# A windowed-attention, Mamba and mixture-of-experts kernel: order of the middle, first-step copies and a few shares of work moved

### What is the reference?

```python
def _mamba(x, in_proj_w, conv_w, conv_b, x_proj_w, dt_proj_w, dt_proj_b, A_log, Dvec, out_proj_w):
    xz = x @ in_proj_w.T
    xs, z = jnp.split(xz, 2, axis=-1)
    ...
    xs = conv_general_dilated(xs_pad, kern, ...) + conv_b      # 4 taps, per channel
    xs = jax.nn.silu(xs)
    dbc = xs @ x_proj_w.T
    dt = jax.nn.softplus(dbc[..., :DT_RANK] @ dt_proj_w.T + dt_proj_b)
    Bm = dbc[..., DT_RANK:DT_RANK + D_STATE]
    Cm = dbc[..., DT_RANK + D_STATE:]
    dA = jnp.exp(dt[..., None] * A)
    dBu = dt[..., None] * Bm[:, :, None, :] * xs[..., None]
    hs = associative_scan(h = dA * h + dBu)                   # along the tokens
    y = jnp.einsum('blds,bls->bld', hs, Cm) + xs * Dvec
    y = y * jax.nn.silu(z)
    return y @ out_proj_w.T

def _L1_ffn_ref(x, gate_w, gate_b, W1, b1, W2, b2):
    probs = jax.nn.softmax(xf @ gate_w + gate_b, axis=-1)
    top2_vals, top2_idx = jax.lax.top_k(probs, 2)
    ...
    h = jax.nn.gelu(xf @ w1 + bb1)
    acc = acc + we[:, None] * (h @ w2 + bb2)                  # for each expert
```

### What does the change do?

The bias additions for chunks 2 and 3 of direction 1 move from VectorE (`raw`) to ScalarE (`scan_begins`). The first two chunks of dt and u are copied across the halves by ScalarE (three copies of dt), VectorE (two of u) and GpSimd (one of u), in place of six DMAs. In the middle, project 0 and conv 0 of image 1 stand earlier and the gate of image 0 (`logits`, `gate rows`) stands later, behind conv 1 of image 1. GpSimd's products begin at step 17 in place of 15. In the halved steps of image 1's scan, the state sum of a step that opens an accumulation is split into two parts, one of which goes behind the next spread.

```diff
@@ -44,7 +44,7 @@
 BEFORE = BLK
 INPUTS_AT = {2: (2,), 4: (3,), 12: (4, 5), 13: (6,), 14: (7,)}
 NHB, NDA, NC = 6, 4, 2
-THIRDS_AT, POOL_FROM = 10, 15
+THIRDS_AT, POOL_FROM = 10, 17
 E_SCAN, E_SLAG = 15, 2
 EXPERTS, EBLK = 8, 2
 EHALF = EXPERTS * EBLK
@@ -78,9 +78,9 @@
 TURNS = [("turn a", 0), ("weigh a", 0), ("turn a", 1), ("scores b", 0), ("weigh a", 1), ("scores b", 1)]
 AFTER = ["softmax b", "turn b", "weigh b", "out", "ln2 centered", "ln2 rstd"]
 PRE = ["project 0", "gates 0", "conv 0", "project 1", "conv 1",
-       "convolved 0", "gates 1", "x_proj 0", "dt 0", "convolved 1", "softplus", "x_proj 1", "dt 1", "scan begins"]
-
-LAST = ["convolved 0", "x_proj 0", "dt 0", "convolved 1", "softplus", "x_proj 1", "dt 1", "scan begins"]
+       "convolved 0", "gates 1", "x_proj 0", "dt 0", "convolved 1", "softplus", "x_proj 1", "u copies", "dt 1", "scan begins"]
+
+LAST = ["convolved 0", "x_proj 0", "dt 0", "convolved 1", "softplus", "x_proj 1", "u copies", "dt 1", "scan begins"]
 
 IN_ORDER = ["project 0", "gates 0", "project 1", "gates 1"], ["project 0", "gates 0", "gates 1", "project 1"]
 POST = ["out_proj", "ln5 centered", "ln5 rstd", "logits", "gate rows"]
@@ -108,12 +108,16 @@
     order += [(st, 0, 0) for st in PRE]
     order += [("scan", 0, k) for k in range(STEPS + 1)]
 
-    between = [("ln3 centered", 1), ("ln3 rstd", 1), ("out_proj", 0), ("ln5 centered", 0), ("ln5 rstd", 0),
-               ("project 0", 1), ("logits", 0), ("gates 0", 1), ("gates 1", 1), ("gate rows", 0), ("conv 0", 1)]
+    between = [("ln3 centered", 1), ("ln3 rstd", 1), ("out_proj", 0), ("project 0", 1), ("ln5 centered", 0), ("conv 0", 1),
+               ("ln5 rstd", 0), ("gates 0", 1), ("gates 1", 1)]
     order += [(st, img, 0) for st, img in between]
     order += [("project 1", 1, 0), ("conv 1", 1, 0)]
     for st in LAST:
         order += [(st, 1, 0)]
+        if st == "convolved 1":
+            order += [("logits", 0, 0)]
+        if st == "softplus":
+            order += [("gate rows", 0, 0)]
     order += [("scan", 1, k) for k in range(STEPS + 1)]
 
     i = EHALF
@@ -402,7 +406,8 @@
         sp_relu, sp_less = sem("sp_relu", SP - BEFORE), sem("sp_less", SP - BEFORE)
         dt_ready, u_ready = sem("dt_ready", SP), sem("u_ready", SP)
         DUPS = 3 * 16
-        dup = [sem(f"dup_{hf}", DIRS * BLK * DUPS) for hf in range(HALVES)]
+        dup = [sem(f"dup_{hf}", (DIRS * BLK - 1) * DUPS) for hf in range(HALVES)]
+        dt_copied, u_copied = sem("dt_copied", 3), sem("u_copied", 3)
         bc_stored = sem("bc_stored", 16 * DIRS)
         c_loaded = [sem(f"c_loaded_{i}", 16 * SPP * STEPS // NC) for i in range(NC)]
         b_loaded, ub_pool = sem("b_loaded", 16 * SPP * pool_products(0, STEPS)), sem("ub_pool", pool_products(0, STEPS))
@@ -449,8 +454,8 @@
             d, hf, b = at_chunk(k)
             queue.wait_ge(u_ready, signal(u_ready, img, k + 1))
             cols = slice(HALF * hf, HALF * hf + HALF)
-            before = DUPS * (BLK * d + b)
-            if img or d or b:
+            before = DUPS * (BLK * d + b - 1)
+            if img or before:
 
                 queue.wait_ge(dup[hf], signal(dup[hf], img, before))
             own, other = (dt_u[d][:, :, 2 * b + i, cols] for i in range(SPP))
...
@@ -538,10 +543,7 @@
             for img in range(IMAGES):
                 bc_store(img, 0)
                 c_load(img, 0)
-                double_first(sp, img, 0)
-                double_second(sp, img, 0)
                 bc_store(img, 1)
-                sp.wait_ge(dup[1], signal(dup[1], img, DUPS))
                 c_load(img, 1)
                 for k in range(STEPS):
                     for c in INPUTS_AT.get(k - 1, ()):
@@ -783,7 +785,7 @@
                         pe.wait_ge(dtr_ready, signal(dtr_ready, img, HALVES * d + hf + 1))
                         if d == 0 and img:
 
-                            pe.wait_ge(cwt_ready, signal(cwt_ready, img))
+                            pe.wait_ge(xm_ready, signal(xm_ready, img))
                             if c == 3:
                                 pe.wait_ge(sp_raw, signal(sp_raw, img, 1))
                         elif d == 0:
@@ -792,6 +794,8 @@
                         if d:
 
                             pe.wait_ge(sp_raw, signal(sp_raw, img, CHUNKS))
+                            if img:
+                                pe.wait_ge(cwt_ready, signal(cwt_ready, img))
                         pe.matmul(ps[:, dt_bank(img, d, c), :], dt_t[96:96 + RANK, d, b, :], half(dtr[d], hf)[96:96 + RANK, :],
                                   start=True, stop=True).then_inc(dt_psum, 1)
                 return stage
...
@@ -837,30 +841,34 @@
                     pe.wait_ge(sp_raw, signal(sp_raw, img, SP))
                 else:
                     pe.wait_ge(yz_ready, signal(yz_ready, img, k // PAIRS_S))
-                for hf in range(HALVES):
+                for hf in halves:
                     pe.matmul(ps[:, Y_BANK + hf, :], skip[:, d, b, :], half(xc[d][:, b, :], hf), start=True, stop=False)
 
-            def sum_states(img, k):
+            def sum_states(img, k, halves=range(HALVES)):
                 _, _, pr = at_step(k)
                 if pr == 0:
-                    open_sum(img, k)
+                    open_sum(img, k, halves)
                 if k == STEPS - 1:
                     pe.wait_ge(hc_ready, signal(hc_ready, img, SPP * k + 1))
                     pe.wait_ge(hc_last, signal(hc_last, img, 1))
                 else:
                     pe.wait_ge(hc_ready, signal(hc_ready, img, SPP * (k + 1)))
-                for hf in range(HALVES):
+                for hf in halves:
                     for i in range(SPP):
                         mm = pe.matmul(ps[CG * i:CG * i + CG, Y_BANK + hf, :], sum_w[:], half(hb[:, unit(k, i) % NHB, :], hf),
                                        start=False, stop=(pr == PAIRS_S - 1))
-                mm.then_inc(y_summed, 1)
+                if hf == HALVES - 1:
+                    mm.then_inc(y_summed, 1)
 
             def scan_begins(img, k):
                 spread(img, 0)
 
             def scan(img, k):
+                parted = [j for j in (k - 1, k - 2) if halved(img, j) and at_step(j)[2] == 0]
                 if halved(img, k) and k < STEPS:
                     spread_half(img, k, 1)
+                if k - 2 in parted:
+                    sum_states(img, k - 2, (1,))
                 if in_scan(img, k):
                     hidden(0, k - E_SCAN)
                 if k + 1 < STEPS:
@@ -869,7 +877,7 @@
                     else:
                         spread(img, k + 1)
                 if k >= 1:
-                    sum_states(img, k - 1)
+                    sum_states(img, k - 1, (0,) if k - 1 in parted else range(HALVES))
                 if in_scan(img, k - E_SLAG):
                     summed(0, k - E_SLAG - E_SCAN)
 
@@ -1158,9 +1166,11 @@
 
             def decays(img, k):
                 d, b, pr = at_step(k)
-                if pr == 0:
+                if k == 0:
+                    act.wait_ge(dt_copied, signal(dt_copied, img, 3))
+                elif pr == 0:
                     for hf in range(HALVES):
-                        act.wait_ge(dup[hf], signal(dup[hf], img, DUPS * (BLK * d + b + 1)))
+                        act.wait_ge(dup[hf], signal(dup[hf], img, DUPS * (BLK * d + b)))
                 for i in range(SPP):
                     if unit(k, i) >= NDA:
                         act.wait_ge(h_scanned, signal(h_scanned, img, unit(k, i) - NDA + 1))
@@ -1182,8 +1192,17 @@
                     act.dma_start(b_sb[CG * j:CG * j + CG, :], bc_dram[img, d, row:row + 1, :].to_broadcast([CG, N])).then_inc(b_loaded, 16)
 
             def scan_begins(img, k):
-                double_first(act, img, 1)
-                double_second(act, img, 1)
+                low, high = slice(0, CG), slice(CG, 2 * CG)
+                act.wait_ge(dt_ready, signal(dt_ready, img, HALVES))
+                act.activation(dt[0][low, 1, :], dt[0][high, 0, :], ACT.Copy).then_inc(dt_copied, 1)
+                act.activation(dt[0][high, 1, :], dt[0][high, 0, :], ACT.Copy).then_inc(dt_copied, 1)
+                act.wait_ge(dt_copied, signal(dt_copied, img, 2))
+                act.wait_ge(u_ready, signal(u_ready, img, HALVES))
+                act.activation(dt[0][high, 0, :], dt[0][low, 0, :], ACT.Copy).then_inc(dt_copied, 1)
+                for c in range(HALVES, CHUNKS):
+                    _, hf, b = at_chunk(c)
+                    act.wait_ge(dt_psum, signal(dt_psum, img, CHUNKS + c + 1))
+                    act.activation(half(dt[1][:, 2 * b, :], hf), ps[:, dt_bank(img, 1, c), :], ACT.Identity, bias=dt_b[:, 1, b:b + 1]).then_inc(sp_raw, 1)
                 act.wait_ge(a_done, 1)
                 decays(img, 0)
 
@@ -1392,10 +1411,18 @@
                 return stage
 
 
+            def u_copies(img, k):
+
+                low, high = slice(0, CG), slice(CG, 2 * CG)
```

(30 more changed lines are left out.)

### What does the profiler show before the change?

The page is one execution under the profiler, slowest core; times in us unless marked ns, Lnnn a source line. Parts: engine busy times, 40 slices in busy tenths (PEclk is TensorE's granted clock), DMA queues, the critical chain, the costliest instruction groups (busy, mean ns, idle before and its releaser), DMA issues.

```text
span 806.4 us, 6248 instructions; the slowest of 8 cores (801.9 to 806.4 us)
## 1 busy us (share of the span) xinstructions
PE 581.7 (72%) x1944; PEld 210.2 (26%) x1944; DVE 613.7 (76%) x587; ACT 410.7 (51%) x517; POOL 473.5 (59%) x270
## 2 busy tenths in 40 slices
PE   5956999926665565556794755665778777799998
PEld 2833443301111111111241211111122221244443
DVE  2498315979999889999539899999889989722443
ACT  4243647858464223242362595652667868063432
POOL 1693001218999979999400269999788868436000
PEclk9888999967786568697897856576688989999999
DMA  8000000143522775545003434424743433113532
GB/s 252 3 1 1 1 1 0 33 111 96 138 79 71 173 175 130 130 123 138 1 0 41 112 80 100 117 77 98 173 106 91 102 71 90 52 30 66 101 69 63
DMA packets 26706, 66.41 MB, mean 82 GB/s; under 512 B 3954, under 2 KB 5250, under 8 KB 26674
## 3 DMA queue, kind: packets, MB, share of 16 engines
q1 hardware_dynamic: 24370, 59.73, 30.8%
q10 hardware_dynamic: 2304, 6.29, 3.4%
HBM read 51.78 MB, written 1.64 MB: 66 GB/s over the span
## 4 chain that ended last, share of the span: by engine, by line
PE 21%; POOL 11%; issue 11%; DVE 10%; DMA 3%; ACT 1%; SPq 1%; ACTq 0%; POOLq 0%; DVEq 0%
POOL arena L1710 7%; PE ps L939 6%; PE ps L927 5%; DVE arena L1463 3%; PE ps L854 2%; DMA arena<-bc_dram 2%; DVE ps L1451 2%; PE ps L881 2%; DVE arena L1481 2%; DMA arena<-arena 2%; PE ps L775 1%; DVE arena L1380 1%; POOL arena L1684 1%; POOL arena L1691 1%; POOL arena L1682 1%
## 5 line engine op out<-in xcount | busy, mean ns | idle before, releaser
L1710 POOL TENSOR_TENSOR arena<-arena 128x1024 f32<-128x1024 f32 x126 | 293.9, 2353 | 80.5 <-DVE arena L1481 44.7
L854 PE MATMUL ps<-arena,sum_w 128*64 128x512 f32 x512 | 182.8, 854 | 79.7 <-POOL arena L1710 78.3
L1481 DVE TENSOR_TENSOR_SCAN arena<-arena,ps 128x1024 f32<-128x1024 f32 x85 | 189.8, 2269 | 0.6
L1169 ACT ACTIVATE arena<-arena,a_neg 128x1024 f32<-128x1024 f32 x119 | 132.9, 1142 | 103.5 <-DMA arena<-arena 44.4
L1435 DVE TENSOR_TENSOR ps<-arena,ps 128x1024 f32<-128x1024 f32 x85 | 99.6, 1212 | 8.1 <-DMA arena<-arena 8.1
L854 PEld LDWEIGHTS ps<-arena,sum_w 128*64 128x64 f32 x512 | 42.3, 180 | 178.8 <-POOL arena L1710 111.7
L1222 ACT ACTIVATE arena<-ps,vec 128x512 f32<-128x512 f32 x64 | 43.9, 688 | 85.5 <-PE ps L927 85.4
L828 PE MATMUL ps<-parts,sel_bc 96*64 96x512 bf16 x188 | 39.7, 513 | 66.0 <-DVE ps L1435 65.9
L1463 DVE TENSOR_TENSOR_SCAN arena<-arena,ps 128x512 f32<-128x512 f32 x68 | 80.9, 1228 | 0.0
L939 PE MATMUL ps<-arena,w 128*128 128x512 f32 x128 | 69.0, 629 | 0.0
L927 PE MATMUL ps<-x_in,w 128*128 128x512 f32 x128 | 68.9, 627 | 0.0
(11 more groups left out here) (166 smaller groups left out, 871.0 us busy)
## 6 DMA issues: line engine op xcount, KB each, us to landing
arena<-bc_dram SPq DMA_DIRECT2D x128, 256.0 KB, 4.3
arena<-arena SPq DMA_DIRECT2D x42, 256.0 KB, 3.9
w_head<-cw_dram SPq DMA_DIRECT2D x32, 256.0 KB, 4.6
x_in<-bc_dram ACTq DMA_DIRECT2D x18, 256.0 KB, 4.5
arena<-arena ACTq DMA_DIRECT2D x6, 256.0 KB, 3.1
x_in<-in_x SPq DMA_DIRECT2D x2, 512.0 KB, 6.6
w<-in_W SPq DMA_DIRECT2D x1, 1024.0 KB
out<-y SPq DMA_DIRECT2D x4, 256.0 KB, 3.8
```

The source lines that it names most:

```text
L854: mm = pe.matmul(ps[CG * i:CG * i + CG, Y_BANK + hf, :], sum_w[:], half(hb[:, unit(k, i) % NHB, :], hf), start=False, stop=(pr == PAIRS_S ...
L1169: act.activation(u_banks(i) if pool_makes(img, k, i) else da[:, unit(k, i) % NDA, :], dt[d][:, SPP * b + i, :], ACT.Exp, scale=a_neg[:, d, ...
L1481: dve.tensor_tensor_scan(hb[:, n % NHB, :], decay, drive, 0.0, ALU.mult, ALU.add).then_inc(h_scanned, 1)
L1710: pool.tensor_tensor(hb[:, n % NHB, :], hb[:, n % NHB, :], cb[:, k % NC, :], ALU.mult).then_inc(hc_ready, 1)
```

### What were the times without the change?

| what | value |
|---|---|
| time, median of 3 | 806.99 us (806.41 to 809.99) |
| profiled execution: its own time | 808.42 us |
| profiled execution: span of its slowest core | 806.4 us (cores: 801.9 to 806.4) |
| TensorE matmul busy | 581.7 us (72%) |
| VectorE busy | 613.7 us (76%) |
| ScalarE busy | 410.7 us (51%) |
| GpSimd busy | 473.5 us (59%) |
| scan of image 0 / middle / scan of image 1 | about 173 to 390 / 390 to 465 / 465 to 700 us |

### What happened to the run time?

The edit hardly moved the run time (-0.38%).

The changed kernel takes 805.44 us (median of 20, 802.49 to 827.33) beside 808.95 us for the kernel before on the same chips (median of 20): a ratio of 0.9962, 95% interval 0.9949 to 0.9975. It is faster by 0.4%, about 3.5 us, where 793.4 us was forecast. Three of the 20 executions of either kernel fell in a slower state of the chip, in which the cores of a die show a lower granted clock; the ratios and their intervals leave such executions out.

What follows compares the result with a forecast made beforehand. Both scans were taken as a VectorE and GpSimd chain without slack; copies 6.6, products from step 17 3.2, middle 2.4 and split sums 1.4 made 13.6 us, hence 793.4 us, range 788 to 800.

Steps and rivals of the forecast that it cites:

- First-step copies by engines in place of DMAs: First steps of both scans: the first product and the GpSimd chain start about 3.3 us earlier per image, 6.6 us together.
- Products of GpSimd from step 17: Scan steps 15 on: VectorE loses a 3.78 us wait, pays about 1.2 us; with less later waiting, 3.2 us gained.
- Conv 1 ends about 11 us earlier: Middle, image 1: with the gate behind it, conv 1 was estimated to end about 11 us earlier than 440.68 + 3.93.
- The gate of image 0, moved behind conv 1 of image 1: Middle: gate (about 5.3 us of VectorE) and its rows (1.4 us) come back behind conv 1, leaving about 4.5 us net.
- The B and C stores of image 1 go out late: Middle, SyncE's queue: stores land later behind expert weights, the first recurrence waits for them; gives back about 2 us.
- The net of the reorder: Middle: conv 1's earlier end, less the returning gate work and the late stores, was to gain 2.4 us.
- State sums of image 1 in two parts: Image 1's scan: two openings with a wait for a spread behind them, about 0.7 us gained each, 1.4 us.
- The strongest way to a slower end: Middle: conv 1 not pulled forward, gate work and late stores outweigh a 6.6 us gain, about 811 us; slower 0.03.

### Why was the prediction right in direction and wrong in size?

The forecast was 793.4 us, 13.6 us below the 806.99 us of the kernel before; measured were 805.44 beside 808.95 us, a gain of 3.5 us. The main cause is SyncE's queue. Its program holds the first expert weight rows of image 0 ahead of the B and C stores of image 1. The change moves the gate behind conv 1, so the weight rows wait for the gate until 450.5 us, the stores go out at 455.7 and 462.5 us, and the first recurrence of image 1 waits 6.75 us for the second one (6.3 us in the mean of the cores). With those weight rows issued behind the stores, and nothing else altered, the kernel took 801.55 us, a ratio of 0.9901 in place of 0.9962, and the wait was gone.

In the mean core the change brought 5.4 us of the 13.6 us forecast. Of the 8.2 us that are missing, the middle accounts for 6.3 us and GpSimd's later start for 3.1 us, while the split sums brought about 1 us more than forecast; another 1.9 us is lost between the mean core and the slowest.

- First-step copies by engines in place of DMAs, forecast 3.3 us per image: right, though the terms that were named (4.02 us of idling, less 1.6 us of copies, plus 1.4 us of additions saved) add up to 3.8. From the end of conv 1 of image 0 to the first product the kernel before took 20.6 us in the mean of the cores, the changed one 17.0 and its four variants 17.1 to 17.4. The first recurrence of image 0 came only 1.0 to 3.4 us earlier, because in these five traces the convolution of image 0, in unchanged code, began 0.2 to 2.3 us later. With the old order of the middle, the stretch before image 1's first recurrence was 3.6 us shorter than before.
- Products of GpSimd from step 17, forecast 3.2 us: this step failed. The scan of image 0 is 0.1 us shorter, and with the products from step 15 again it was no longer. The forecast took VectorE's wait of 3.78 us at step 15 for a cost that goes away with the product in front of it. Most of it moved: the next two waits grew from 1.87 and 1.36 to 2.88 and 3.00 us, behind GpSimd, which waited 5.53 us for the C load of the next step. Over steps 14 to 18 the waits fell by 0.9 us in the mean of the cores, and the product that VectorE took over costs 1.2 us. That nothing but the C load bounds this place is read from the rows and wasn't tested. Of the 3.2 us, only 2.6 came from rows (3.78 less 1.2).
- Conv 1 ends about 11 us earlier: right, 11.7 us.
- The gate of image 0, moved behind conv 1 of image 1, costs 6.7 us there: too small. The stretch from conv 1 to the first product is 9.5 us longer with the new order than with the old one (26.0 beside 16.5 us). Beside its VectorE time, the copy of its rows holds the dt projection of direction 1, for those rows and its weights share a tile; that projection took 5.86 us of TensorE in the trace with the stores ahead, and the first spread stands behind it.
- The B and C stores of image 1 go out late, behind the weight rows, forecast 2 us: the right mechanism, and the term that was mis-sized most. It cost 6.3 us. Two store landings stand in a row in it, 5.68 and 4.52 us. In the kernel before they took 2.0 us (issue at 444.93, the load that waits for it at 446.94) and 3.7 us, the second behind copy DMAs and hidden behind other waits. The gate's rows took 3.47 us to land, where 2.0 us passed before from their issue to that of the weight rows. The net of the reorder was forecast as a gain of 2.4 us (the terms named, 11 less 6.7 less 2, give 2.3) and is a loss of 3.9 us up to the first recurrence of image 1: 11.9 us earlier at conv 1, 9.5 and 6.3 us later behind it, against the changed kernel with the old order of the middle.
- State sums of image 1 in two parts, forecast 1.4 us: undersized for the mean core and of little use to the metric. Without the split the scan of image 1 was 2.9 us longer in the mean and the mean core 3.5 us slower, but the ratio only 0.0010 higher. In the changed kernel the four fastest cores took 227.3 to 229.7 us for that scan and the four slowest 232.0 to 233.2 us. Around the first split sum, the mean granted clock was 0.83 to 0.94 on the first four and 0.67 to 0.77 on the other four, where VectorE waited longer for its spreads, 2.13 and 1.72 us on one of them beside 0.86 us on the fastest core. Which comes first, the clock or the pattern of the work, isn't shown.
- The metric: the forecast carried the sum of one core over to the slowest. The mean core gained 5.4 us, the time 3.5 us, since the cores now spread over 13.8 us where they spread over 4.5 us. The two groups of the last point make up about 4 us of it. The two cores with the lowest mean granted clock (0.809 and 0.806) ended last, and the two highest (0.835 and 0.829) lie at 791.5 and 797.7 us. The order of the middle has a part too: in the mean of the executions the cores spread over 11.1 us in the changed kernel, 5.4 us with the old order of the middle (four executions) and 5.0 us in the kernel before. Why the order matters to the spread stays open.
- The strongest way to a slower end had conv 1 not pulled forward, at 811 us. It was pulled forward, and the loss came behind it, through the gate and the stores.

The Trainium skill, "DMA: Bandwidth & Descriptors", section "Queues, rings and completion order", says that the semaphore increment of a DMA lands only after every earlier write of that DMA engine, whichever queue it came from. The traces fit: the 128 KB store that was issued right behind three 256 KB weight loads landed after 5.68 us, and the one that was issued alone let its load go after 2.0 us. No run here tells this from the time that the loads' bytes take on the same engines.

### What carries over to other kernels?

When a stage moves later, look at every in-order queue for what stands behind a wait on that stage, the DMA-issuing engine's first: a store needed now behind a load needed much later costs the delay plus the landing times; here 6.3 us. Price a wait by asking what would end it next; of the 3.78 us that VectorE waited at step 15 of image 0's scan nothing was gained net, as later waits grew and the moved product had to be paid. And when the metric is the slowest of several cores, look at the gain core by core: the split sums brought the mean core 3.5 us and the time about 0.1%.

### What did the runs show of the hardware?

A 128 KB store from on-chip memory to DRAM let its dependent load issue after 2.0 us with an idle queue, and landed after 5.68 us behind three 256 KB broadcast loads, after 4.52 us behind two, and after 3.7 us behind copy DMAs of 256 KB. Copies of 64 partitions by 1024 float32 into other partitions took 0.69 us on VectorE and 1.06 us on ScalarE, and one within its partitions took 1.03 us on GpSimd; the two DMAs in a row that they replace took 4.03 and 3.03 us. Within one execution of one kernel, cores with a mean granted TensorE clock of 0.67 to 0.77 in a stretch of 30 us and cores with 0.83 to 0.94 there differed by 2.3 to 5.9 us in a scan of about 230 us.
